# Set attention: projections on 128 rows and on 64-row halves, weighed tails added by VectorE

**Profiler page.** One profiled execution on the slowest core, in us unless ns is written; L12 is line 12 of the kernel. 1 busy time (PEld: TensorE's weight loads), 2 busy tenths in 40 slices (PEclk: granted clock), 3 DMA queues, 4 the chain that ended last, 5 costly groups with the idle time before them and its releaser, 6 DMA issues. The chain is left out here.

```text
span 5131.7 us, 72239 instructions
## 1 busy us (share of the span) xinstructions
PE 4128.1 (80%) x20332; PEld 2059.9 (40%) x20332; DVE 2810.5 (55%) x4864; ACT 2149.3 (42%) x4488; POOL 1234.8 (24%) x1426
## 2 busy tenths in 40 slices
PE   4669999886699998848888797999994406999992
PEld 3323333333233333422666464444442104677662
DVE  3978888649788886451444232777777501111113
ACT  2536666535366665322666122656652101111110
POOL 5730000007300000020222000222212274444430
PEclk8879999998799999955999898999996658999996
DMA  6632222106322221000111102544440003433345
GB/s 82 181 115 79 79 74 80 37 1 184 112 81 77 77 80 34 0 7 2 25 25 25 34 0 46 91 84 79 79 84 28 27 0 82 107 102 100 105 103 161
DMA packets 412754, 354.95 MB, mean 69 GB/s; under 512 B 68157, under 2 KB 370192, under 8 KB 412624
## 3 DMA queue, kind: packets, MB, share of 16 engines
q1 hardware_dynamic: 381648, 309.24, 23.4%
q0 software_dynamic: 22528, 37.85, 3.6%
q10 hardware_dynamic: 8448, 6.29, 0.4%
HBM read 246.46 MB, written 105.55 MB: 69 GB/s over the span
## 5 line engine op out<-in xcount | busy, mean ns | idle before, releaser
L796 DVE TENSOR_REDUCE att_neg_max<-att_s_ps 128x1 f32<-128x512 f32 x1536 | 995.2, 685 | 195.7 <-PE att_s_ps L610 188.7
L738 ACT ACTIVATE att_probs<-att_st_ps 128x1024 f32<-128x1024 f32 x768 | 750.2, 1016 | 404.3 <-PE att_st_ps L673 404.3
L610 PE MATMUL att_s_ps<-main_H 96*128 96x512 bf16 x1536 | 556.1, 395 | 97.4 <-DVE att_neg_max L796 62.4
L673 PE MATMUL att_st_ps<-main_H 99*128 99x512 bf16 x1536 | 460.5, 382 | 13.2 <-DMA main_H<-att_max_rows 6.5
L2566 PE MATMUL slots_hid_ps<-slots_xT,slots_w 96*128 96x512 f32 x960 | 420.3, 594 | 0.0
L654 PE MATMUL att_o_ps<-att_probs,att_v_sb 128*32 128x512 f32 x3072 | 409.5, 605 | 1.4 <-ACT att_probs L738 1.4
L2603 ACT ACTIVATE slots_hid<-slots_hid_ps 128x512 f32<-128x512 f32 x240 | 143.3, 597 | 617.1 <-PE slots_hid_ps L2566 617.1
L610 PEld LDWEIGHTS att_s_ps<-main_H 96*128 96x128 bf16 x1536 | 132.9, 97 | 609.6 <-DVE att_neg_max L796 510.1
L2577 PE MATMUL slots_out_ps<-slots_w,slots_hid 128*128 128x192 f32 x1920 | 318.7, 326 | 1.3 <-DVE slots_y L2627 1.3
L2577 PEld LDWEIGHTS slots_out_ps<-slots_w,slots_hid 128*128 128x128 f32 x1920 | 311.1, 190 | 2.0 <-issue 2.0
L771 POOL CAST att_max_parts<-att_neg_max 128x16 bf16<-128x16 f32 x96 | 18.9, 196 | 1214.6 <-DVE att_neg_max L796 1214.6
(11 more groups left out here) (311 smaller groups left out, 7067.7 us busy)
## 6 DMA issues: line engine op xcount, KB each, us to landing
slots_w<-in_L_ffn_w_dram SPq DMA_DIRECT2D x80, 576.0 KB, 5.1
main_H<-q_parts SPq DMA_DIRECT2D x576, 64.0 KB, 2.2
main_H<-k_parts SPq DMA_DIRECT2D x576, 64.0 KB, 2.2
sets_v_rep<-v_rows SPq DMA_DIRECT2D x256, 128.0 KB, 4.8
v_rows<-proj_v_sb SPq DMA_DIRECT2D x96, 256.0 KB, 3.1
att_v_sb<-v_rows SPq DMA_DIRECT2D x96, 256.0 KB, 2.9
q_parts<-main_H SPq DMA_DIRECT2D x96, 192.0 KB, 2.3
k_parts<-main_H SPq DMA_DIRECT2D x96, 192.0 KB, 2.6
```

The source lines that it names most:

```text
L610: pe.matmul(s_ps[:, m % 2, :], q_sb[0:96, s, h, P * q:P * q + P], k_sb[0:96, s, h, :], start=True, stop=True).then_inc(s_done, 1)
L673: last = pe.matmul(st_ps[:, h, :], k_sb[0:ROWS, s, h, P * t:P * t + P], q_sb[0:ROWS, s, h, :], start=True, stop=True)
L738: act.activation(probs[:, t % 2, 2 * half:2 * half + 2, :], st_ps[:, 2 * half:2 * half + 2, :], ACT.Exp, scale=SCALE).then_inc(exp_done, 1)
L796: dve.tensor_reduce(neg_max[:, s % 2, h, q:q + 1], s_ps[:, m % 2, :], AX.X, ALU.max, negate=True).then_inc(s_read, 1)
```

**Old kernel.**

| what | value |
|---|---|
| median of three runs | 5131.32 us |
| the profiled execution's own time | 5133.64 us |
| its span in the profile | 5131.7 us |
| PE busy over the span | 4128.1 us (80%) |
| DVE busy over the span | 2810.5 us (55%) |
| ACT busy over the span | 2149.3 us (42%) |
| first and last projection matmul (L2037) of the stage | 3171.3 and 3831.8 us |
| last matmul of the stage (L2119) | 3902.2 us |
| 3500 to 3600 us: PE, DVE, ACT, POOL busy | 93.81, 72.11, 58.71, 20.22 us |
| 3500 to 3600 us: granted clock | 0.98 of full speed |

**Reference program.**

```python
qkv = x @ Wqkv.T                      # x: layer-normalised features, 192 -> 3 * 192
q, k, v0 = ...                        # per head
v = einsum('bhti,bhtj,eij->bhte', k, v0, Wv3) + bv
k_cum, v_cum = cumsum(k, axis=2), cumsum(v, axis=2)
K, V = sums over sets of 16, 32, ..., 512 tokens       # differences of the cumulated sums
logits = where(mask, einsum('bhtd,bhsd->bhts', q, K) * scale, -inf)
K_tail, V_tail = sums from the start of the token's block of 16 up to the token
tail_logits = sum(q * K_tail, axis=-1) * scale
att = softmax(concatenate([logits, tail_logits[..., None]], -1), -1)
out = einsum('bhts,bhsd->bhtd', att[..., :-1], V) + att[..., -1:] * V_tail
h = h + out.transpose(0, 2, 1, 3).reshape(B, T, C) @ Wproj.T
```

**Patch.**

- The 192 features are turned as 128 rows, and as the last 64 rows written twice, once on each half of the 128 partitions (ScalarE makes the second copy of these 64 columns).
- Each result is then one matmul over 128 rows and one over 64 rows. Keys A and B, and values A with the mixed result, are projected as pairs: two matmuls over 128 rows, and then two over 64 rows, one on each half of the array, into two banks. Each pair claims both banks ahead of its first matmul, and is copied out once both are full.
- In the order of the ring and of the engines, keys A moves back to keys B, and the mixed result moves forward to values A.
- The identity matmuls of `values` go. VectorE adds the weighed tail to the values as it takes them out of PSUM; ScalarE's `copy_out` goes.
- The weights of the projections are loaded with 21 transfers where there were 7.

```diff
 K_A, K_B, V_A, Q_A, Q_V_B = range(5)
+PAIRS = {K_A: (K_A, K_B), V_A: (V_A, Q_V_B), Q_A: (Q_A,)}
+THIRDS = (K_A, V_A, Q_A)
+REST = D - P
...
         order += [("act", "probs", s - 1, 0, c) for c in range(2) if o]
-        order += [("act", "proj", s + 1, V_A)] if x else []
+        order += [("act", "proj", s + 1, n) for n in PAIRS[V_A] if x]
         order += [("dve", "logits", s, 0, c) for c in range(2) if v]
         order += [("act", "probs", s - 1, 1, c) for c in range(2) if o]
-        order += [("act", "proj", s + 1, K_A)] if x else []
         order += [("act", "probs", s - 1, 2, c) for c in range(2) if o]
         order += [("dve", "logits", s, 1, c) for c in range(2) if v]
-        order += [("act", "proj", s + 1, K_B)] if x else []
+        order += [("act", "proj", s + 1, n) for n in PAIRS[K_A] if x]
         order += [("act", "probs", s - 1, 3, c) for c in range(2) if o]
         order += [("act", "v_set", s - 1)] if o else []
-        order += [("act", "proj", s + 1, Q_V_B)] if x else []
         order += [("dve", "tails", s - 1, 0)] if o else []
...
         order += [("act", "proj", s + 1, Q_A)] if x else []
-        order += [("act", "values", s - 1, 0), ("dve", "tails", s - 1, 1)] if o else []
+        order += [("dve", "values", s - 1, 0), ("dve", "tails", s - 1, 1)] if o else []
         order += [("dve", "logits", s, 3, c) for c in range(2) if v]
-        order += [("act", "values", s - 1, 1)] if o else []
+        order += [("dve", "values", s - 1, 1)] if o else []
         order += [("dve", "out", s - 1, c) for c in range(2) if o]
...
         st = Store(nc, stage, "sets")
-        wqkv = st.sb("wqkv", [C2, 2, 5, P])
+        wqkv = st.sb("wqkv", [P, 5, P])
+        wqkv_rest = st.sb("wqkv_rest", [P, 3, P])
         wproj = st.sb("wproj", [P, 2, D])
...
         shift = st.sb("shift", [P, 2, TT])
-        rows = st.sb("rows", [P, 2, TT, D])
-        xT = st.sb("xT", [C2, 2, SEQ])
+        rows = st.sb("rows", [P, 2, TT, D + REST])
+        xT = st.sb("xT", [P, 2, SEQ])
         qkv = st.sb("qkv", [P, 2, 5, SEQ])
...
         loaded, zeroed = st.sem("loaded"), st.sem("zeroed")
-        stats_done, var_done, roots_done, rows_done = st.sem("stats_done"), st.sem("var_done"), st.sem("roots_done"), st.sem("rows_done")
+        stats_done, var_done, roots_done = st.sem("stats_done"), st.sem("var_done"), st.sem("roots_done")
+        rows_done, rest_done = st.sem("rows_done"), st.sem("rest_done")
         filled, act_out, dve_out = st.sem("filled"), st.sem("act_out"), st.sem("dve_out")
...
             def _(sp):
-                for n, first in ((K_A, D), (V_A, 2 * D), (Q_A, 0)):
-                    sp.dma_start(wqkv[:, :, n, :], wqkv_t[:, :, first:first + P]).then_inc(loaded, 16)
-                for n, at, first in ((K_B, 0, D + P), (K_B, 64, D + P), (Q_V_B, 0, P), (Q_V_B, 64, 2 * D + P)):
-                    sp.dma_start(wqkv[:, :, n, at:at + D - P], wqkv_t[:, :, first:first + D - P]).then_inc(loaded, 16)
+                for n, at, first, width in ((K_A, 0, D, P), (V_A, 0, 2 * D, P), (Q_A, 0, 0, P), (K_B, 0, D + P, REST), (K_B, REST, D + P, REST),
+                                            (Q_V_B, 0, P, REST), (Q_V_B, REST, 2 * D + P, REST)):
+                    columns, into = slice(first, first + width), slice(at, at + width)
+                    half = slice(REST, P) if n in (K_B, Q_V_B) else slice(0, REST)
+                    third = THIRDS.index({K_B: K_A, Q_V_B: V_A}.get(n, n))
+                    sp.dma_start(wqkv[0:C2, n, into], wqkv_t[:, 0, columns]).then_inc(loaded, 16)
+                    sp.dma_start(wqkv[C2:P, n, into], wqkv_t[0:P - C2, 1, columns]).then_inc(loaded, 16)
+                    sp.dma_start(wqkv_rest[half, third, into], wqkv_t[P - C2:C2, 1, columns]).then_inc(loaded, 16)
                 sp.dma_start(wproj[0:C2, 0, :], wproj_t[:, 0, :]).then_inc(loaded, 16)
...
                     sp.dma_start(bias[PAD * n:PAD * n + HD, 1:2], column).then_inc(loaded, 16)
-                sp.wait_ge(loaded, 16 * (7 + 2 + 7 + GH + 2 + 3 * GH))
+                sp.wait_ge(loaded, 16 * (3 * 7 + 2 + 7 + GH + 2 + 3 * GH))
...
                     pe.wait_ge(rows_done, s * TT + TT)
+                    pe.wait_ge(rest_done, s + 1)
                     for c in range(2):
...
                         for q in range(TT):
-                            last = pe.transpose(to[0:C2, P * q:P * q + P], rows[:, s % 2, q, C2 * c:C2 * c + C2], idn[:, :])
+                            last = pe.transpose(to[:, P * q:P * q + P], rows[:, s % 2, q, P * c:P * c + P], idn[:, :])
                         last.then_inc(filled, 1)
-                def project(s, n):
+                def project(s, first):
                     pe.wait_ge(act_out, is_out("x", s, 1))
-                    to = claim("proj", s, n)
-                    for c in range(2):
-                        last = pe.matmul(to, wqkv[:, c, n, :], xT[:, c, :], start=(c == 0), stop=(c == 1))
-                    last.then_inc(filled, 1)
+                    to = [claim("proj", s, n) for n in PAIRS[first]]
+                    for dst, n in zip(to, PAIRS[first]):
+                        pe.matmul(dst, wqkv[:, n, :], xT[:, 0, :], start=True, stop=False)
+                    for k, dst in enumerate(to):
+                        half = slice(REST * k, REST * k + REST)
+                        pe.matmul(dst, wqkv_rest[half, THIRDS.index(first), :], xT[half, 1, :], start=False, stop=True).then_inc(filled, 1)
...
                         pair = i if part == 0 else B_HEADS[i] // 2
-                        pe.matmul(to[PAD * i:PAD * i + PAD, :], v_pair[:, part, PAD * i:PAD * i + PAD], probs_t[:, pair, :], start=True, stop=False)
-                    pe.wait_ge(dve_out, is_out("tails", s, part))
-                    pe.matmul(to, idn[:, :], tail[:, part, :], start=False, stop=True).then_inc(filled, 1)
+                        last = pe.matmul(to[PAD * i:PAD * i + PAD, :], v_pair[:, part, PAD * i:PAD * i + PAD], probs_t[:, pair, :], start=True, stop=True)
+                    last.then_inc(filled, 1)
                 def project_out(s):
-                    pe.wait_ge(act_out, is_out("values", s, 1))
+                    pe.wait_ge(dve_out, is_out("values", s, 1))
                     for c in range(2):
...
                         weigh(s, 1)
-                    if x:
-                        project(s + 1, K_A)
                     if o:
...
                     if x:
-                        project(s + 1, K_B)
+                        project(s + 1, K_A)
                     if o:
...
                         turn_sets(s - 1)
-                    if x:
-                        project(s + 1, Q_V_B)
                     if v:
...
                     for q in range(TT):
-                        act.activation(rows[:, at, q, :], H[:, NB * q + s, :], ACT.Identity, bias=shift[:, at, q:q + 1],
+                        act.activation(rows[:, at, q, 0:D], H[:, NB * q + s, :], ACT.Identity, bias=shift[:, at, q:q + 1],
                                        scale=rstd[:, at, q:q + 1]).then_inc(rows_done, 1)
+                    act.wait_ge(rows_done, s * TT + TT)
+                    act.activation(rows[:, at, :, D:D + REST], rows[:, at, :, P:D], ACT.Copy).then_inc(rest_done, 1)
...
                     for c in range(2):
-                        empty(xT[:, c, :], bank("x", s, c)[0:C2, :], "x", s, c)
+                        empty(xT[:, c, :], bank("x", s, c), "x", s, c)
...
                     to = qkv[:, s % 2, n, :]
-                    act.wait_ge(filled, is_filled("proj", s, n))
+                    pair = K_A if n == K_B else V_A if n == Q_V_B else n
+                    act.wait_ge(filled, is_filled("proj", s, PAIRS[pair][-1]))
                     if n in (K_A, K_B, Q_A):
...
-                def copy_out(s, part):
-                    empty(out_t[:, part, :], bank("values", s, part), "values", s, part)
-
...
                         copy_projection(s + 1, V_A)
+                        copy_projection(s + 1, Q_V_B)
                     if o:
                         copy_probs(s - 1, 1)
-                    if x:
-                        copy_projection(s + 1, K_A)
                     if o:
...
                     if x:
+                        copy_projection(s + 1, K_A)
                         copy_projection(s + 1, K_B)
...
                         copy_sets(s - 1)
-                    if x:
-                        copy_projection(s + 1, Q_V_B)
                     if v:
...
                         copy_projection(s + 1, Q_A)
-                    if o:
-                        copy_out(s - 1, 0)
                     if has(s + 2):
...
                         copy_values(s, 1)
-                    if o:
-                        copy_out(s - 1, 1)
                     if v:
...
+                def add_tails(s, part):
+                    dve.wait_ge(filled, is_filled("values", s, part))
```

(10 more changed lines are left out.)

**Outcome.** New time over old: 0.9969, so close to no change.

| | before | after |
|---|---|---|
| median of ten runs | 5132.4 us (5126.85 to 5137.12) | 5115.59 us (5112.73 to 5120.73) |
| ratio, 95% interval | | 0.9969 (0.9959 to 0.9978) |
| span of the profiled execution | 5131.7 us | 5116.2 us |
| PE, DVE, ACT busy over the span | 4128.1, 2810.5, 2149.3 us | 4091.4, 2828.1, 2139.5 us |

The change makes the kernel 0.3% faster, 16.8 us by the medians.

A forecast was written before the change was run, and what follows sets the result against it. TensorE, about 94% busy, was not taken as the only limit: VectorE feeds it and empties banks. About 1.1 us a step over 16 steps gives 18 us, drain and loads about cancel: 5131 less 18 is 5113 us, range 5088 to 5134.

The forecast's parts named there:

- the gain of a step: Set attention, one repeat of 43.85 us: about 1.1 us won of 3.9 us taken from TensorE; 18 us over 16 steps.
- The first identity matmul: Ahead of the keys VectorE waits 4.74 us for: its replacement addition fits into that wait, so 1.06 us is won.
- The second identity matmul: Replaced, with the copy behind it, by an addition before 3.7 us of VectorE work; TensorE then waits: +0.3 us.
- The projections: Paired 64-row matmuls save TensorE 1.8 us a step, mostly where VectorE leads; 0.2 to 0.5 us counts.
- The loads: Ahead of the stage: fourteen more weight loads cost about as much as the drain gives, 2 us.
- The drain: Set attention's drain: gives 2 us, about cancelled by the fourteen more weight loads.
- The strongest way to the other side: TensorE stalls 1 us at each of two pairs, VectorE loses 0.3 us more: step +1 us, 5147 us; slower 0.15.

**Why the prediction came out right, and which of its terms were wrong.**

The prediction was 5113 us, faster, and 5115.59 us was measured. The direction and the total held. That the total was met so closely is luck: the gain of a step, the work on one sequence in the pipeline, was twice what was forecast (2.27 us against 1.1, in steps in which TensorE's granted clock stays at 1.00), and the loads and the clock, of which one was put too low and the other left out, took most of the surplus back.

**The main cause of the gain.** It is the part of the change in which VectorE adds the weighed tails: with that part alone the kernel took 5105.34 us (0.9946 of before, 0.9929 to 0.9963), and a step without a drop of the clock fell from 43.84 to 41.96 us. Both identity matmuls of about 1.06 us stood between results that VectorE waited for. The other part, the projections on 128 and 64 rows, took 5166.07 us alone (1.0063, 1.0046 to 1.0079), and on top of the tails it costs about 10 us. Over 13 steps, from the second scan of the values' sums to the fifteenth, it then costs nothing: 5.1 us won in steps without a drop, 4.9 us lost to more drops. It costs 6.9 us in the loads and 4.1 us while the pipeline fills.

**The first identity matmul, 1.06 us a step: right.** It stood ahead of the repeated keys for which VectorE waited 4.74 us. From the start of the weighed tail's multiply (at 3563.42 us before and 3601.18 us after) to the next outer product it took 7.04 us before and 6.04 us after.

**The second identity matmul, said to lose 0.3 us a step: wrong, it wins.** The prediction put VectorE's other work behind the new addition and let TensorE wait for the residual additions. That wait came (0.57 us), but the stretch became shorter. From the start of the last values matmul to the scan of the values' sums it took 6.90 us before (3531.37 to 3538.27) and 6.21 us after (3570.39 to 3576.60), 0.69 us less. Two things were missed. The durations of VectorE's instructions add up to more than the time they take together: from the new addition to the scan the durations are 0.69 + 0.22 + 1.16 + 2.28 + 1.01 + 0.22 = 5.58 us, and the stretch took 5.08, as an instruction begins before the one ahead of it ends. And with ScalarE's copy gone the last exponentials start earlier, so the 0.49 us that VectorE waited for them before is gone. How much each of the two gave was not taken apart.

**The projections, said to win 0.2 to 0.5 us a step of the 1.8 us that TensorE saves: right.** Alone they took 0.41 us off a step without a clock drop. The logits come earlier, for VectorE waited 1.55 us for them and no longer does, but the scan of the keys waits 0.96 us for keys B, copied late behind its pair, and the query projection's wait for the tail's bank grew from 0.22 to 1.63 us. That projection work counts only in part is borne out by the kernel without half of the projection matmuls. With 4.5 us of work fewer a step, its step without a drop comes to about 42.1 us, 1.7 us less than before; this is an estimate, put together from parts of two steps, as each of its 13 steps has a drop. The drops took the gain back, and it needed 5137.24 us in all.

**The loads, said to cost about 2 us: too small.** With 14 more transfers the first projection comes 6.9 us later. Cutting the 7 loads into 21 and nothing else took 5145.48 us against 5132.67 us and put it off by 8.9 us; in the profiles 4.4 us more lie in stages ahead that the edit does not touch. They are issued one by one on one queue, 0.52 us each in the changed kernel (21 in 10.9 us), and the whole stage waits behind them. **The drain, said to give 2 us: too small**, 5.9 us.

**TensorE's clock: missing from the sum.** The step was taken as 43.85 us throughout, but 5 of 13 steps of the kernel before are about 1.6 us longer, each with a drop of the granted clock to about half. After the change 7 of 13 are longer, and the drops cost 14.8 us instead of 7.9. In the kernel with the projections alone 9 of 13 are, and cost 30.0 us, 22.1 us more than before and so most of its 33 us loss. In these two kernels they begin at the end of TensorE's wait of 1.6 us for the tail's bank or up to 2.0 us behind it; this wait is 0.2 us long with the old projections, where the drops stand behind a wait of 1.1 us for a bank of logits. The number of drops also varies by itself: in the kernel whose loads alone were cut up 3 of 13 steps had one, though its steps are those of before. So the 6.9 us between before and after, from one profile each, are known to a few microseconds only. With three useless matmuls a step in that wait the projections alone took 5139.12 us and the changed kernel 5101.01 us, both faster by more TensorE work, and their steady steps have no drop. The Trainium skill, in "TensorE: Matmul & The Clock Gate" under "What's actually happening", says the throttled state is the default and activity releases it; the runs agree, in that without half of the projection matmuls the mean clock was 0.94 instead of 0.99, and with filler it was 1.00. The amount of work alone does not order the kernels: the changed one does less of it than the one with the projections alone, and had 0.97 against 0.95.

The sum as measured, by the two profiles: 13 steps 2.27 us shorter each, -29.5; clock +6.9; loads and the copy ahead of the stage +6.9; the filling of the pipeline +2.3; the drain -5.9; the rest of the kernel, of which this change touches nothing, +3.8 us. That is -15.5 us. The +2.3 us was not taken apart, and the +3.8 us is within what the kernel before itself varies (5126.85 to 5137.12 us). The strongest way to the other side, at 5147 us, had paired results stalling TensorE by 1 us at each pair. The waits behind the pairs were 0.18 and 0.25 us; the harm of the new projections lay elsewhere: in the clock behind a single wait, in the loads, and in the filling of the pipeline.

**What to carry to other kernels.**

A 94% busy engine need not set the time alone: where two engines feed each other, count work by how far it stands between a result and the wait for it. Of 4.5 us of projection matmuls left out of a step about 1.7 us counted. Work taken from TensorE off that path turns into waits, and drops of its clock were seen behind such waits. So measure steps with and without a drop apart from each other, and look at the clock itself: in the kernel without half of the projection matmuls even the shortest steps had a drop, and the step times alone hide it. Transfers cost their issue one after another where a stage waits for the last of them.

**What the runs showed of the hardware that was not expected.**

- A wait of TensorE of 1.6 us in each step was followed by a granted clock of about 0.5, for about 7 us and once 10, in 9 of 13 steps of the kernel with the projections alone, and in none of the same kernel with the wait filled. Adding work made two kernels faster, by 27 and 14.6 us.
- The kernel without half of the projection matmuls had the fewest matmuls a step and the lowest clock, 0.94, with a drop in every step, and was no faster than before.
- Six instructions of VectorE in a row took 0.5 us less than the sum of their durations in the trace.
